# Normalisation moved to ScalarE, constants spread on chip, routing by replacement, and a new order

### Which function is being tuned?

```python
x = x + xcond0(layernorm(x), ctx, ctx, tau, delta)     # 16 heads of 8; softmax((qk*tau+delta)/sqrt(8))
x = x + ffn0(layernorm(x))                             # 16 experts of width 64 + a shared one, top 2
x = x + xcond1(layernorm(x), ctx, ctx, tau, delta)
x = x + ffn1(layernorm(x))                             # 8 experts of width 512, each takes 65 tokens

def layernorm(x): return (x - mean(x)) / sqrt(var(x) + 1e-5)

def ffn0(x):
    expert_values, expert_indices = top_k(sigmoid(x @ gate_w + gate_b), k=2)
    expert_values = expert_values / sum(expert_values)
    # all experts: (silu(x @ wg) * (x @ wu)) @ wd; the two chosen ones, weighted
    return x + mlp(x, shared) + sum(expert_values * selected)

def ffn1(x):
    scores = softmax(x @ router_w.T)                   # per batch and expert:
    gate_vals, sel_idx = top_k(swapaxes(scores), 65)   # the expert takes its 65 tokens
    h = gelu(x[sel_idx] @ w1 + b1); y = h @ w2 + b2
    return zeros.at[sel_idx].add(y * gate_vals)
```

### What does the change do?

Normalisation moves from VectorE to ScalarE as x * rstd + shift, with shift = -mean * rstd from GpSimd. The bias rows, delta, the head constants and the selection matrix are no longer loaded as full matrices: one row of 768 values is loaded and spread over the partitions by a product with ones, and the others are made on chip from a few columns. The routing finds its two experts, and the end of the choosing its last token, by replacing the found values instead of by their indices. The score product is one instruction per batch. The lists of steps of all engines are in a new order, with other places for the products of zeros; load order changes too.

```diff
-            act.dma_start(rows_sb[:], rows.partition_broadcast(P)).then_inc(ld_rows, 16)
+            act.dma_start(row1[:], rows).then_inc(ld_rows, 16)
-            sp.dma_start(att_flat[:, 0:HG * S2], head_sel).then_inc(ld_head, 16)
-            sp.dma_start(sel32, selection).then_inc(ld_sel, 16)
-            sp.dma_start(late_sb[:], late).then_inc(ld_late, 16)
+            sp.dma_start(wT_sb[:, 1], wT[:, 1]).then_inc(ld_wT[1], 16)
...
+            sp.dma_start(iota_slot[:], slots).then_inc(ld_slots, 16)
...
-            pool.dma_start(yT[:].rearrange("p b e c -> p (b e c)")[:, 0:B * S2],
-                           delta.partition_broadcast(P)).then_inc(ld_delta, 16)
...
                 link(pool.tensor_scalar(veps[b][:], mv[b][:, :, 1], EPS, None, ALU.add))
-                pool.tensor_tensor(rstd[b][:], veps[b][:], mhalf[:], ALU.pow).then_inc(rstd_ready[b], 1)
+                pool.tensor_scalar(shift[b][:], mv[b][:, :, 0], -1.0, None, ALU.mult)
+                link(pool.tensor_tensor(rstd[b][:], veps[b][:], mhalf[:], ALU.pow))
+                pool.tensor_tensor(shift[b][:], shift[b][:], rstd[b][:], ALU.mult).then_inc(rstd_ready[b], 1)
...
-            def gate_onehot(f):
-                pool.wait_ge(onehot_ready, BH * (f + 1))
-                sc = score[f][:].rearrange("p q b e -> p (q b e)")[:, :, None].broadcast_to([P, TH * E1, CAP])
-                pool.tensor_tensor(gated[f].rearrange("p q b e c -> p (q b e) c"),
-                                   onehot[f].rearrange("p q b e c -> p (q b e) c"), sc, ALU.mult).then_inc(gated_ready, 1)
+            def gate_onehot(f, bl):
+                pool.wait_ge(onehot_ready, BH * f + bl + 1)
+                pool.tensor_tensor(gated[f][:, :, bl], onehot[f][:, :, bl],
+                                   score[f][:, :, bl][:, :, :, None].broadcast_to([P, QT, E1, CAP]),
+                                   ALU.mult).then_inc(gated_ready, 1)
...
+            def normalise(s, b):
+                act.wait_ge(rstd_ready[b], s + 1)
+                for q in range(QT):
+                    act.activation(xn[b][:, q, :], xs[b][:, q, :], ACT.Identity, bias=shift[b][:, q:q + 1],
+                                   scale=rstd[b][:, q:q + 1]).then_inc(xn_ready[b], 1)
...
-            def normalise(s, b):
-                dve.wait_ge(rstd_ready[b], s + 1)
-                for q in range(QT):
-                    dve.tensor_scalar(xn[b][:, q, :], xs[b][:, q, :], mv[b][:, q, 0:1], rstd[b][:, q:q + 1],
-                                      ALU.subtract, ALU.mult).then_inc(xn_ready[b], 1)
...
-                link(dve.max_index(m8ix[:], m8[:], work))
-                link(dve.tensor_copy(m8ixf[:], m8ix[:]))
-                link(dve.tensor_scalar(chosen, iota_s, m8ixf[:, 0:1], None, ALU.is_equal))
-                link(dve.scalar_tensor_tensor(chosen, work, -1.0, chosen, ALU.is_equal, ALU.add))
+                link(dve.tensor_copy(m1[:, 0:1], m8[:, 0:1]))
+                link(dve.match_replace(work, m1[:], work, -1.0))
+                link(dve.tensor_scalar(chosen, work, -1.0, None, ALU.is_equal))
...
+            def spread_rows(bank):
+                claim([bank], rows_ready, 1)
+                pe.wait_ge(ld_rows, 16)
+                pe.wait_ge(ones1_ready, 1)
+                pe.matmul(ps[:, bank, 0:R_N], ones1[:], row1[:, 0:R_N], start=True, stop=True).then_inc(rows_spread, 1)
...
-                pe.wait_ge(gated_ready, f + 1)
+                pe.wait_ge(gated_ready, BH * f + min(BH, (4 * n + 3) // (QT * NM) + 1))
```

On TensorE's list, around the turn to the last layer:

```diff
-                (turn_slots, 0, 5), (turn_att, 1, 2, 6), (turn_att, 1, 3, 7), (project_out, 1, 2, 6),
-                (project_out, 1, 3, 7), (gather, 0, 0, 5, 4), (keep_warm, 3, 7), (gather, 0, 1, 7, 6),
-                (turn_x, 3, 3, 5), (turn_x, 3, 2, 4), (keep_warm, 1, 3), (router, 1, 5), (up1, 0, 0, 7, 6),
-                (up1, 0, 1, 5, 4), (turn_scores, 1, 3), (up1, 0, 2, 2, 1), (up1, 0, 3, 3, 0), (down1, 0, 0, 7),
-                (turn_gated, 0, 0, 6), (down1, 0, 1, 5), (up1, 0, 4, 7, 4), (up1, 0, 5, 5, 2), (down1, 0, 2, 1),
-                (down1, 0, 3, 3), (turn_gated, 0, 1, 6), (turn_gated, 0, 2, 0), (turn_gated, 0, 3, 7),
...
+                (keep_warm, 4, 6), (turn_slots, 0, 6), (values, 1, 3, 5), (turn_att, 1, 2, 7), (gather, 0, 0, 6, 4),
+                (turn_values, 1, 3, 7), (project_out, 1, 2, 5), (turn_gated, 0, 0, 3), (turn_att, 1, 3, 7),
+                (turn_gated, 0, 1, 6), (project_out, 1, 3, 7), (turn_gated, 0, 2, 5), (turn_gated, 0, 3, 4),
+                (turn_gated, 0, 4, 7), (gather, 0, 1, 6, 5), (turn_x, 3, 2, 4), (turn_x, 3, 3, 3), (keep_warm, 1, 2),
+                (router, 1, 4), (up1, 0, 0, 6, 5), (up1, 0, 1, 7, 4), (turn_scores, 1, 3), (up1, 0, 2, 2, 1),
```

More of the change, by code:

```diff
@@ L66, with build @@
 C_TAU = C_DM + 1
-C_ID = C_TAU + B
+C_PT = C_TAU + B
+C_SEL = C_PT + HG
+C_GB = C_SEL + E0
+C_ID = C_GB + E0
 C_N = C_ID + P
[L70 to L77, removed]
+R_BV, R_BO, R_N = 0, 2 * D, 4 * D
+def build(nc, x, ctxT, wT, cols, rows, slots, wg, wu, wd, wds, w1, w2, out):
     x_batch = x.rearrange("b (p q) d -> b p (q d)", q=QT)
@@ L95, in build @@
         rows_sb = sb("rows_sb", [P, R_N])
-        late_sb = sb("late_sb", [P, F_N])
+        iota_slot = sb("iota_slot", [P, CAP])
+        row1 = sb("row1", [1, R_N + B * S2])
+        ones1 = sb("ones1", [1, P])
         zeros_b = sb("zeros_b", [P, P], BF16)
@@ L119, in build @@
         rstd = [sb(f"rstd{b}", [P, QT]) for b in range(B)]
+        shift = [sb(f"shift{b}", [P, QT]) for b in range(B)]
         mhalf = sb("mhalf", [P, QT])
@@ L186, in build @@
         xsel = sb("xsel", [P, E1, BH, CAP])
-        xsel_flat = xsel[:].rearrange("p e b c -> p (e b c)")
-        dl_head, ctx_once = (xsel_flat[:, i * B * S2:(i + 1) * B * S2].rearrange("p (b k) -> p b k", b=B) for i in range(2))
+        ctx_flat = xsel[:].rearrange("p e b c -> p (e b c)")[:, 0:B * S2]
+        ctx_once = ctx_flat.rearrange("p (b k) -> p b k", b=B)
         yT = sb("yT", [P, BH, E1, CAP])
@@ L214, in build @@
         zeros_b_ready = sem("zeros_b_ready")
+        ones1_ready = sem("ones1_ready")
+        rows_spread = sem("rows_spread")
+        rows_ready = sem("rows_ready")
+        delta_spread = sem("delta_spread")
+        delta_in = sem("delta_in")
         bf16_ready = sem("bf16_ready")
@@ new lines, in _ @@
+                (residual_base, 1, 2), (residual_base, 1, 1), (weigh0, 0, 0), (weigh0, 0, 1), (weigh0, 0, 2),
+                (weigh0, 0, 3), (root, 1, 3), (residual_base, 1, 3), (weigh0, 0, 4), (weigh0, 0, 5), (weigh0, 0, 6),
+                (weigh0, 0, 7), (weigh0, 1, 0), (weigh0, 1, 1), (residual_base, 2, 0), (root, 2, 0), (weigh0, 1, 2),
+                (weigh0, 1, 3), (weigh0, 1, 4), (weigh0, 1, 5), (weigh0, 1, 6), (weigh0, 1, 7),
+                (residual_base, 2, 1), (root, 2, 1), (weigh0, 2, 0), (weigh0, 2, 1), (weigh0, 2, 2), (root, 3, 0),
@@ L423, in _ @@
+                (weigh0, 2, 3), (weigh0, 2, 4), (weigh0, 2, 5), (weigh0, 2, 6), (weigh0, 2, 7), (weigh0, 3, 0),
+                (weigh0, 3, 1), (weigh0, 3, 2), (root, 3, 1), (weigh0, 3, 3), (weigh0, 3, 4), (weigh0, 3, 5),
+                (weigh0, 3, 6), (root, 2, 2), (weigh0, 3, 7), (residual_base, 2, 2), (residual_base, 2, 3),
+                (root, 2, 3), (gate_onehot, 0, 0), (gate_onehot, 0, 1), (root, 3, 2), (root, 3, 3),
+                (gate_onehot, 1, 0), (gate_onehot, 1, 1),
             ):
@@ L436, in ctx_twice, with rows_copy, delta_copy, head_delta @@
                 act.activation(ctx_sb[:], ctx_once[:, :, None, :].broadcast_to([P, B, 2, S2]), ACT.Copy).then_inc(ctx_ready, 1)
+            def rows_copy(bank):
+                act.wait_ge(rows_spread, 1)
+                act.activation(rows_sb[:], ps[:, bank, 0:R_N], ACT.Copy).then_inc(rows_ready, 1)
+            def delta_copy(bank):
+                act.wait_ge(delta_spread, 1)
+                act.activation(dl32.rearrange("p b k -> p (b k)"), ps[:, bank, 0:B * S2], ACT.Copy).then_inc(delta_in, 1)
+            def head_delta():
+                act.wait_ge(ld_cols, 16)
+                act.wait_ge(delta_in, 1)
+                for e in range(HG):
+                    act.activation(head_rows[:, :, e, :], dl32, ACT.Identity, bias=cols_sb[:, C_PT + e:C_PT + e + 1],
+                                   scale=cols_sb[:, C_DM:C_DM + 1]).then_inc(head_ready, 1)
             def narrow_constants():
-                act.wait_ge(ld_sel, 16)
-                act.activation(sel_b[:], sel32, ACT.Copy).then_inc(bf16_ready, 1)
                 act.wait_ge(ld_cols, 16)
+                act.activation(sel_b[:].rearrange("r (e i) -> r e i", i=I0),
+                               cols_sb[0:NROWS, C_SEL:C_SEL + E0][:, :, None].broadcast_to([NROWS, E0, I0]),
+                               ACT.Copy).then_inc(bf16_ready, 1)
                 act.activation(ident_b[:], ident, ACT.Copy).then_inc(bf16_ready, 1)
+            def normalise(s, b):
[3 more added lines that the diff above has]
```

(110 more changed lines are left out.)

272 lines of the change are left out of this document (86 added, 186 removed).

### What does the profiler show before the change?

The page is one execution under the profiler, slowest core; times in us unless marked ns, Lnnn a source line. Parts: engine busy times, 40 slices in busy tenths (PEclk is TensorE's granted clock), DMA queues, the critical chain, the costliest instruction groups (busy, mean ns, idle before and its releaser), DMA issues.

```text
span 209.3 us, 4347 instructions
## 1 busy us (share of the span) xinstructions
PE 187.0 (89%) x1563; PEld 148.9 (71%) x1563; DVE 140.8 (67%) x414; ACT 92.7 (44%) x246; POOL 65.1 (31%) x106
## 2 busy tenths in 40 slices
PE   8359899999979979999989988889499999999985
PEld 3236556677759767767678965646289999999975
DVE  3179942799898697882897789989925985222241
ACT  3005367445643417538655221562046675444630
POOL 6269540304815904031419740001900004200000
PEclk9967999999999999999999999999958999999999
DMA  5999910000000000000000000000000000000001
GB/s 147 224 320 429 404 66 2 0 0 3 3 0 3 2 0 3 0 0 3 0 2 3 0 2 3 0 3 0 0 0 0 3 0 3 2 27 3 25 3 50
DMA packets 3926, 9.09 MB, mean 43 GB/s; under 512 B 449, under 2 KB 2881, under 8 KB 3649
## 3 DMA queue, kind: packets, MB, share of 16 engines
q1 hardware_dynamic: 3136, 7.78, 10.4%
q10 hardware_dynamic: 720, 0.90, 1.7%
q0 software_dynamic: 48, 0.13, 0.6%
HBM read 8.28 MB, written 0.52 MB: 42 GB/s over the span
## 4 chain that ended last, share of the span: by engine, by line
PE 59%; DVE 24%; issue 6%; DMA 5%; ACT 3%; POOL 2%; SPq 1%; DVEq 0%; POOLq 0%
PE ps L1141 8%; PE ps L1152 7%; PE ps L1080 5%; PE ps L1058 5%; DMA xs<-in_x 5%; PE ps L1172 4%; PE ps L945 4%; DVE nm L679 3%; DVE xn L654 3%; PE ps L969 3%; PE ps L980 3%; PE ps L904 2%; DVE hid L747 2%; DVE sg L746 2%; PE ps L911 2%
## 5 line engine op out<-in xcount | busy, mean ns | idle before, releaser
L408 POOL TENSOR_TENSOR hid<-hid,wb_sb 128x256 f32<-128x256 f32 x32 | 22.7, 730 | 29.4 <-ACT wb_sb L517 28.6
L546 ACT ACTIVATE wg_sb<-ps,cols_sb 128x130 f32<-128x130 f32 x64 | 18.1, 378 | 15.5 <-PE ps L1152 13.2
L1058 PE MATMUL ps<-xnT,wg_sb 128*128 128x256 f32 x72 | 22.1, 393 | 0.5 <-DVE hid L747 0.5
L474 ACT ACTIVATE probs<-ps 128x512 f32<-128x512 f32 x32 | 17.0, 601 | 9.3 <-PE ps L980 9.3
L510 ACT ACTIVATE sg<-ps 128x256 f32<-128x256 f32 (+1 forms) x36 | 13.8, 383 | 16.5 <-PE ps L1058 14.8
L679 DVE TENSOR_REDUCE nm<-ps 128x16 f32<-128x1024 f32 x16 | 18.8, 1219 | 3.3 <-PE ps L948 3.2
L1058 PE MATMUL ps<-xnT,wu_sb 128*128 128x256 f32 x64 | 19.0, 379 | 0.0
L654 DVE TENSOR_SCALAR xn<-xs,mv,rstd 128x128 f32<-128x128 f32 x32 | 16.6, 568 | 2.6 <-POOL rstd L378 2.6
L1080 PE MATMUL ps<-wd_sb,hid 128*128 128x128 f32 x144 | 18.0, 276 | 0.0
L1141 PE MATMUL ps<-xsel,w_sb 128*128 128x130 f32 x128 | 17.5, 293 | 0.1
L452 ACT ACTIVATE xnT<-ps 128x256 f32<-128x256 f32 x16 | 6.0, 382 | 25.7 <-PE ps L904 25.5
(11 more groups left out here) (137 smaller groups left out, 356.6 us busy)
## 6 DMA issues: line engine op xcount, KB each, us to landing
w_sb<-in_w SPq DMA_DIRECT2D x2, 2048.0 KB, 16.4
wg_sb<-in_wg SPq DMA_DIRECT2D x1, 576.0 KB, 8.3
xs<-in_x SPq DMA_DIRECT2D x4, 128.0 KB, 8.3
wu_sb<-in_wu SPq DMA_DIRECT2D x1, 512.0 KB, 10.1
wd_sb<-in_wd SPq DMA_DIRECT2D x1, 512.0 KB, 8.5
out_x<-xb SPq DMA_DIRECT2D x8, 64.0 KB, 1.5
hid<-in_selection SPq DMA_DIRECT2D x1, 384.0 KB, 11.1
rows_sb<-in_rows ACTq DMA_DIRECT2D x1, 264.0 KB, 9.3
```

Of the source, the lines that this page charges most:

```text
L408: pool.tensor_tensor(h, h, wb_sb[:, m % NG0, :], ALU.mult).then_inc(hid0_ready, 1)
L474: act.activation(probs[n % 2][:, 2 * r:2 * r + 2, :], ps[:, bank, :].rearrange("p (j s) -> p j s", j=2), ACT.Exp, scale=ISQ).then_inc(prob ...
L546: ins = act.activation(hid1[e % 2][:, j, :], src, ACT.Gelu, bias=cols_sb[:, C_B1 + NJ * e + j:C_B1 + NJ * e + j + 1])
L1058: ins = pe.matmul(ps[:, bank, k * S:(k + 1) * S], w[:, e, :].rearrange("d e i -> d (e i)"), xnT[b][:], start=True, stop=True)
```

### What were the times without the change?

| | before |
|---|---|
| profiled execution, us | 211.06 |
| its span, us | 209.3 |
| TensorE products busy | 187.0 us (89%), 1563 instructions |
| VectorE busy | 140.8 us (67%), 414 instructions |
| ScalarE busy | 92.7 us (44%), 246 instructions |
| GpSimd busy | 65.1 us (31%), 106 instructions |
| normalisation on VectorE (line 654) | 16.6 us, 32 instructions of 568 ns |
| products of zeros (line 894) | 12.4 us, 35 instructions |
| chain that ended last, by engine | TensorE 59%, VectorE 24%, issue 6%, DMA 5% |

### Did it help?

Run time went down by 3.2%.

The changed kernel takes 204.91 us (median of four runs, 204.07 to 205.41) against 211.75 us before: a ratio of 0.968, 95% interval 0.963 to 0.972. In a later run it took 204.11 against 211.71 us, a ratio of 0.964 (0.958 to 0.970). The profiled execution is of 204.07 us, its span 202.2 us against 209.3.

The account below looks back on a forecast made before the run. TensorE was taken as nearly full over most of the span, with time to gain where it waits or does movable work. Terms -3 -1.5 -2 -0.5 -1.5 -2 +2 gave some -8.5 us: 203.0 us, between 197.5 and 209.0.

Parts of the forecast that it names:

- The start: Start of the kernel: the chain waits for x until 12.1 us beside loads that the change shrinks; 1.5 us gained.
- Normalisation next to the score product: Turn to the last expert layer: two normalisations, 3.94 us beside GpSimd's score product, take about 0.8 on ScalarE; about 3 us gained.
- by the clock: Turn, window from 150 to 160 us: some 1.5 us more gained if TensorE's granted clock, averaging 0.66, stays up.
- Early transposes: Full stretch of TensorE: the split score product lets transposes of the gated matrix come early; about 2 us leaves it.
- A shorter end of choosing: End of choosing: shorter selection gains some 0.5 us.
- The middle: Middle: VectorE loses most of 16.6 us of normalisation and part of the routing; TensorE's small gaps return perhaps 2 us.
- added steps: On the path: two more GpSimd instructions per normalisation and two products that spread rows cost together about 2 us.
- The way to the other side: ScalarE, in order: normalisations waiting for GpSimd delay work behind; 0.7 us for each of sixteen, ending at 214 us; slower: 0.12.

### Why was the prediction right, and which terms were mis-sized?

The main cause of the measured outcome is the start. With the constants loaded small, and normalisation, routing, score product and the order of the main steps left as they were, the kernel before took 0.984 of its time (0.974 to 0.994), some 3.3 us less and so about half of the 6.8 us that the whole change gives (206.57 instead of 211.56 us by the medians), and its first score product began at 12.0 instead of 17.7 us. The whole change took 204.91 us where 203.0 was forecast, within the range given. That the sum came so near is in part luck: the turn gave 3.4 us less than its two terms, and the start 2.7 us more than its own.

- **The start was to give 1.5 us.** The changed kernel is 4.2 us ahead at its first score product, and the small loads alone 5.7 us. The forecast counted only the landing of x at 12 us. It left out that TensorE had first waited 3.17 us for the first layer's projection weights, and that its granted clock was then 0.66 from 10 to 20 us, so that eight products took 1.92 us where they take 1.16 at the full clock of 2.4 GHz. Which of the old loads held up these weights is shown only in part: they landed 7.8 us after their issue before, 4.4 us in the changed kernel, and 5.5 us with all five old loads put back into it, where TensorE did not wait for them. There it waited 2.42 us for the second layer's weights, which stood behind rows copied to all partitions in ScalarE's queue, and the kernel took 207.35 us. With the two loads that are copied to all partitions (rows and delta, 392 KB) left out again, those weights landed after 6.1 us instead of 9.7, TensorE did not wait, and the kernel took 204.45 us. The Trainium skill, DMA: Bandwidth & Descriptors, section "Queues, rings and completion order", says that a DMA engine takes turns between the queues that have work; a transfer that only lengthens one queue behind the loads of x then need not slow the weights in another, and the run with the three other loads put back behind x agrees with that (204.45 against 204.11 us).

- **Normalisation next to the score product was to give 3 us at the turn, and 1.5 us by the clock.** The two did slow each other: before, two normalisations on VectorE took 3.94 us beside a score product of 3.67, and 0.60 us just ahead of it. The Trainium skill, SBUF — State Buffer, section "Who interferes with whom", states that VectorE shares one pair of its ports with GpSimd as a lock: where an instruction of VectorE uses it, the one that issues first holds it to its end and the other waits; ScalarE has ports of its own. The trace of before agrees with the lock, by the same 3.94 and 0.60 us; what ScalarE takes beside a running score product was not seen at this place. But the turn got only 1.1 us shorter, and the move to ScalarE gave at most 0.3 of it. With normalisation put back on VectorE in the new order, its two instructions took 0.60 us and the turn was 31.9 us, against 31.6 in the changed kernel, at the same granted clock of 0.95 over the turn. There the score product, split and earlier, was already over: its new place alone ended the hindrance. And a turn with the hindrance came out as short: with the small loads alone VectorE still took 3.94 us and TensorE still waited 2.60, yet the turn was 31.7 us, at a clock of 0.99, where it was 32.7 before at 0.94. The new order also moved other work: products of zeros in the turn fell from 5.8 to 2.4 us, 20 transposes of the gated matrix (2.7 us) came in, and TensorE waits 2.8 us for the choosing on VectorE. The clock rose from 0.66 to 1.00 between 150 and 160 us, but is 0.66 between 135 and 140 us: over the turn it gained only 0.01, and what it gave stands in the tail, where it is 1.00 instead of 0.97.

- **Early transposes were to take 2 us out of the tail.** The tail got 1.4 us shorter. TensorE's products in it take 47.6 instead of 51.1 us, by the transposes that are gone and by the higher clock, in shares that no run separates; but it is idle for 2.0 us more, of which 1.5 are waits behind the second choosing. Put back among the last experts, the transposes cost 4.3 us of span, of which 2.8 are waits for ScalarE that this placement made, while the turn got no shorter (32.0 us): where they now stand they are free.

- **A shorter end of choosing was to give 0.5 us.** From the last maximum to the slots it took 3.1 us (137.14 to 140.25) and now 2.6 (133.82 to 136.39). That step is as forecast; no run shows what the end gained by it.

- **The middle was to give 2 us, and added steps were to cost 2 us.** The middle got 0.4 us shorter. In it VectorE is busy for 68.6 instead of 80.3 us, and TensorE for 96.5 of 104.5 us where it was 98.3 of 104.9: work taken off VectorE moved little. What the added steps cost was not measured by itself; the two spreading products (1.8 us) stand in the start. With normalisation put back on VectorE in the new order the kernel took 209.08 us; that shows at most that the new order needs ScalarE, not that the move gave 4 us: the old order, on VectorE and with small loads, came out of the first experts at 117.2 us, before the changed kernel (118.0).

- **The way to the other side**, ScalarE's list held up by the longer root, did not come about: in the changed kernel no wait of TensorE for ScalarE is longer than 0.7 us.

The terms summed to 8.5 us, the stages give 7.1 us of span, and the medians 6.8. Against the small loads alone the whole change is 1.7 to 2.5 us faster by the medians of separate runs; in the profiled executions the only stage that is over 1 us shorter than there is the tail (52.6 against 54.0 us).

### What carries over to other kernels?

Look at the first microseconds as a stage of their own: see which transfer the first products wait for, and where it stands in its queue. Small constants that were loaded as full matrices can be loaded as one row and spread by a product with ones. Loads that are needed late can stand behind the urgent ones in the same queue; here three such loads cost nothing that was measured. Before a shorter instruction is put down to the engine it moved to, see whether what hindered it still runs beside it. When a whole order is changed with a part, undoing the part measures the order too; doing the part alone in the old order is the better test of what it gives.

### What did the runs show of the hardware that was not expected?

DMA engines can be as busy and move far less: from 5 to 10 us, 0.92 busy and 216 GB/s before, 1.01 and 273 GB/s with all five old loads put back, 0.97 and 282 GB/s with three of them, 1.03 and 354 GB/s with none. Spreading by TensorE costs little: the product that spreads delta over the partitions took 0.69 us, the one for the rows 1.12 us. An unhindered normalisation is not faster on ScalarE: the median of 32 instructions is 483 ns there and was 347 ns on VectorE. And the time of the kernel before went mostly with the granted clock from run to run on one chip: 207.9 and 208.8 us at 0.983 and 0.984, but 211.6 and 212.2 us at 0.959. The changed kernel, whose TensorE has no gap from 5 to 15 us, stayed between 203.7 and 205.4 us in all its eight runs, at 0.983 and 0.992. At 0.983 alone it took 204.9 to 205.4 us, 2.5 to 3.9 us less than the two runs of the kernel before at that clock; so, as an estimate from these few runs, about half of the gain is clock that the changed kernel does not lose.
